# Attention with a router beside it: the router's input transposes take another PSUM bank

## The edit

The router's two input transposes leave the slot bank in u = 2 and become a tenant "x" of the two projection banks, numbered with the projections and put at the end of u = 1. ScalarE copies them out twice, plain into xT and rounded into xT_hi. VectorE makes xT_lo from these two tiles in SBUF, where it read the slot bank. The output product no longer waits for xT_lo. xT shares its storage with hidden. router_silu stands ahead of phi and of the normalisations in u = 3, where it stood behind phi.

```diff
-        xT_hi, xT_lo = sb("xT_hi", [P, BT], FP32R), sb("xT_lo", [P, BT], FP32R)
-        hidden, hidden_t, r1 = sb("hidden", [P, BT]), sb("hidden_t", [P, BT]), sb("r1", [P, BT])
+        xT, xT_hi, xT_lo = sb("xT", [P, BT]), sb("xT_hi", [P, BT], FP32R), sb("xT_lo", [P, BT], FP32R)
+        hidden, hidden_t, r1 = xT, sb("hidden_t", [P, BT]), sb("r1", [P, BT])
...
-            return ([("v", ahead, ((u + 2) // 2) % 2, u % 2)] if ahead < NB else []) + there
+            return (([("v", ahead, ((u + 2) // 2) % 2, u % 2)] if ahead < NB else []) + there
+                    + ([("x", s - 3)] if u == 1 and has_hidden(s) else []))
...
-                    + ["x"] * has_hidden(s) + ["out"] * has_rest(s) + ["hidden"] * has_hidden(s)
+                    + ["out"] * has_rest(s) + ["hidden"] * has_hidden(s)
...
# TensorE, project(what): after the wait for the bank's last but one tenant
+                elif what[0] == "x":
+                    r = what[1]
+                    pe.wait_ge(s_xn, r + 1)
+                    for q in range(BQ):
+                        last = nc.tensor.transpose(bank[:, q * P:(q + 1) * P], xn[:, (r // 2) % RING_XN, 2 * (r % 2) + q, 0:D], k.ident[:, :])
...
-            def router_input(r):
-                for q in range(BQ):
-                    last = nc.tensor.transpose(slot_ps[:, q * P:(q + 1) * P], xn[:, (r // 2) % RING_XN, 2 * (r % 2) + q, 0:D], k.ident[:, :])
-                last.then_inc(s_slot, 1)
...
-                        if has_z(s):
-                            pe.wait_ge(s_z, s + 3)
                         if has_rest(s):
                             pe.wait_ge(s_an, s)
                         else:
+                            pe.wait_ge(s_z, s + 3)
                             pe.wait_ge(s_hT_hi, 2)
...
-                    if u == 2 and has_hidden(s):
-                        if has_rest(s):
-                            pe.wait_ge(s_o, 4 * (s - 1) + 4)
...
-                        pe.wait_ge(s_xn, s - 2)
-                        router_input(s - 3)
...
                     if u == 2 and has_rest(s):
                         pe.wait_ge(s_o, 4 * (s - 1) + 4)
-                        if has_hidden(s):
-                            pe.wait_ge(s_xlo, s - 2)
                         output_product((s - 1) % 2)
...
                         broadcast(3)
+                    if ("x", s - 3) in number and u == 1:
+                        project(("x", s - 3))
...
# ScalarE
+                elif what[0] == "x":
+                    if what[1] >= 1:
+                        act.wait_ge(s_r1, what[1])
+                    A(xT[:, :], bank[:, 0:BT], ACT.Copy).then_inc(s_xhi, 1)
+                    A(xT_hi[:, :], bank[:, 0:BT], ACT.Copy).then_inc(s_proj_out, 1)
...
-                    if u == 2 and has_hidden(s):
-                        act.wait_ge(s_slot, fill(s, "x"))
-                        A(xT_hi[:, :], slot_ps[:, 0:BT], ACT.Copy).then_inc(s_xhi, 1)
...
# VectorE
             def router_low(r):
-                dve.wait_ge(s_xhi, r + 1)
-                tt(xT_lo[:, :], slot_ps[:, 0:BT], xT_hi[:, :].bitcast(FP32), ALU.subtract).then_inc(s_xlo, 1)
+                dve.wait_ge(s_proj_out, number["x", r] + 1)
+                tt(xT_lo[:, :], xT[:, :], xT_hi[:, :].bitcast(FP32), ALU.subtract).then_inc(s_xlo, 1)
...
                     if u == 3 and ahead:
                         hT_low(s + 2)
+                    if u == 3 and has_hidden(s):
+                        router_silu(s - 3)
...
-                    if u == 3 and has_hidden(s):
-                        router_silu(s - 3)
                     if u == 3 and down:
                         normalise_for_router(s - 2)
```

More of the change, by code:

```diff
@@ L880, in projected @@
             ahead = s + (u + 2) // UNITS
-            return ([("v", ahead, ((u + 2) // 2) % 2, u % 2)] if ahead < NB else []) + there
-        number = {what: n for n, what in enumerate(first + [w for g in range(LAST) for w in projected(g)])}
+            return (([("v", ahead, ((u + 2) // 2) % 2, u % 2)] if ahead < NB else []) + there
+                    + ([("x", s - 3)] if u == 1 and has_hidden(s) else []))
         def proj_bank(n):
@@ L913, in placed_in @@
             return (s - 6) // 2 if s % 2 == 0 and 6 <= s <= NB + 4 else None
+        number = {what: n for n, what in enumerate(first + [w for g in range(UNITS * (NB + 5)) for w in projected(g)])}
         def fills(s):
             return (["up2"] * has_down(s) + ["b0", "b1"] * has_rest(s) + ["down"] * has_down(s) + ["b2", "b3"] * has_rest(s)
-                    + ["x"] * has_hidden(s) + ["out"] * has_rest(s) + ["hidden"] * has_hidden(s)
+                    + ["out"] * has_rest(s) + ["hidden"] * has_hidden(s)
                     + ["z_an"] * (has_z(s) or has_rest(s)) + ["up0"] * has_rest(s))
@@ L1175, in _ @@
                             pe.wait_ge(s_a, s)
+                        elif has_down(s):
+                            pe.wait_ge(s_x, s - 1)
+                        else:
+                            pe.wait_ge(s_hidden, 2 * (s - 3))
                         pe.wait_ge(s_xlo, s - 2)
@@ L1263, in _ @@
                         A(num[s % 2][:, u, :], num_ps[:, :], ACT.Copy).then_inc(s_num_out, 1)
+                    if s < NB or u == 1:
                         for what in projected(g):
```

## What the kernel has to compute

```
x = x + 0.5 * moe(layernorm(x))             # 8 experts, the 2 best of a router, silu
x = x + block(layernorm(x))                 # block(y): a = y + linear_attention(ln1(y)), 16 heads; a + gelu(ln2(a) @ Wf1) @ Wf2
x = x + 0.5 * moe(layernorm(x))             # the same router and experts
# moe(h):  logits = silu(h @ rw1 + rb1) @ rw2 + rb2;  h + the sum over the 2 best experts, softmax weights
```

## The kernel as it stood

| | |
|---|---|
| median of three runs | 2175.13 us (2174.01 to 2187.51) |
| profiled execution, own time | 2178.32 us |
| its span | 2176.5 us |
| TensorE busy | 1710.5 us (79%) |
| VectorE busy | 1496.9 us (69%) |
| ScalarE busy | 1058.5 us (49%) |
| GpSimd busy | 940.9 us (43%) |
| mean granted TensorE clock | 0.953 |

### Its profile

How to read it: one execution, slowest core, us unless ns; L and a number is a source line. 1 busy time by engine, 2 the same in 40 slices (tenths; PEclk the granted TensorE clock), 3 DMA queues, 4 the chain that set the end, 5 groups by cost and what they waited for, 6 DMA issues and landing times. The chain is left out here.

```text
span 2176.5 us, 36387 instructions
## 1 busy us (share of the span) xinstructions
PE 1710.5 (79%) x12531; PEld 1385.8 (64%) x12531; DVE 1496.9 (69%) x4213; ACT 1058.5 (49%) x1897; POOL 940.9 (43%) x1071
## 2 busy tenths in 40 slices
PE   3432799993899999989898989989898843999970
PEld 2321577772687777777777777777777642777750
DVE  6663577773787777777787787778787532777753
ACT  1210566663555555545554555555454412666650
POOL 5776255555433244244334434433442240555560
PEclk9999999997999999999999999999999956999995
DMA  5532566761000000000000000000000004666637
GB/s 162 165 138 88 211 237 235 245 223 47 11 11 8 9 18 15 10 18 19 10 17 19 19 8 19 16 13 14 18 19 1 11 28 159 217 228 228 218 133 234
DMA packets 89313, 190.32 MB, mean 87 GB/s; under 512 B 15869, under 2 KB 54442, under 8 KB 78122
## 3 DMA queue, kind: packets, MB, share of 16 engines
q1 hardware_dynamic: 50986, 133.29, 18.0%
q0 software_dynamic: 27392, 46.18, 7.8%
q10 hardware_dynamic: 10752, 8.52, 1.2%
HBM read 131.08 MB, written 56.85 MB: 86 GB/s over the span
## 5 line engine op out<-in xcount | busy, mean ns | idle before, releaser
L511 POOL DMA_INDIRECT expert_rows<-f_rows_out,f_dest x312 | 311.6, 999 | 313.7 <-DVE f_rows_out L729 240.7
L1289 POOL TENSOR_TENSOR at_sc<-at_sc 128x512 f32<-128x512 f32 x128 | 165.6, 1294 | 444.3 <-DVE at_sc L1407 443.9
L436 ACT ACTIVATE f_hid<-f_up_ps,f_w 128x512 f32<-128x512 f32 x312 | 214.6, 688 | 169.3 <-PE f_up_ps L346 146.8
L1399 DVE SCALAR_TENSOR_TENSOR at_qk<-at_exps,at_relus 128x512 f32<-128x512 f32 x256 | 177.2, 693 | 140.9 <-ACT at_relus L1201 140.5
L1407 DVE TENSOR_TENSOR at_sc<-at_s_ps,at_mask 128x384 f32<-128x384 f32 x512 | 251.3, 547 | 1.1 <-PE at_s_ps L1014 1.1
L706 DVE TENSOR_TENSOR f_hid_lo<-f_hid,f_hid_hi 128x512 fp32r<-128x512 f32 x312 | 208.1, 688 | 14.5
L1011 PE MATMUL at_s_ps<-at_qk 64*128 64x256 f32 x1024 | 171.0, 411 | 6.6 <-issue 5.6
L974 PE MATMUL at_slot_ps<-wo,raw 128*128 128x128 f32 x1024 | 129.3, 288 | 54.7 <-DVE at_xT_lo L1453 54.7
L1263 ACT ACTIVATE raw<-at_num_ps 128x512 f32<-128x512 f32 x128 | 76.3, 596 | 195.3 <-PE at_num_ps L1056 185.8
L1051 PE MATMUL at_num_ps<-at_sc,at_vals 128*64 128x256 f32 x1024 | 161.8, 393 | 10.3 <-DVE at_den L1559 5.2
L1200 ACT ACTIVATE at_exps<-at_proj_ps 128x512 f32<-128x512 f32 x253 | 152.3, 602 | 35.5 <-PE at_proj_ps L994 28.6
(11 more groups left out here) (291 smaller groups left out, 4596.7 us busy)
## 6 DMA issues: line engine op xcount, KB each, us to landing
f_w<-split_weights SPq DMA_DIRECT2D x78, 1028.0 KB
f_got<-sent_rows SPq DMA_DIRECT2D x78, 264.0 KB
split_weights<-f_split SPq DMA_DIRECT2D x8, 1024.0 KB
x<-expert_rows POOLq DMA_DIRECT2D x64, 128.0 KB, 3.2
f_w<-expert_rows SPq DMA_DIRECT2D x32, 256.0 KB, 4.0
expert_rows<-f_rows_out,f_dest POOLq DMA_INDIRECT x312
sent_rows<-f_pads ACTq DMA_DIRECT2D x16, 264.0 KB, 2.9
x<-in_L_attn_x SPq DMA_DIRECT2D x16, 256.0 KB, 5.6
```

The lines of the kernel that those rows point to most:

```text
L436: A(hid[:, c, :], up_ps[n % 4][:, :], ACT.Silu, bias=w[:, i % RING_W, 4 * HID + c:4 * HID + c + 1].bitcast(FP32)).then_inc(s_silu, 1)
L511: g.indirect_dma_start(out=k.back[:, :], out_offset=bass.IndirectOffsetOnAxis(dest[:, i % RING_DEST, q:q + 1], 0), in_=rows_out[:, i % RIN ...
L1289: g.tensor_tensor(sc[:, n % RING_SC, :, 3, :], sc[:, n % RING_SC, :, 1, :], sc[:, n % RING_SC, :, 2, :], ALU.add).then_inc(s_sum, 1)
L1399: stt(full, exps[:, p % 2, :], 1.0, relus[:, p % 2, :], ALU.min, ALU.add).then_inc(s_phi, 1)
```

## On the chip

Faster: a run takes 3.2% less time than it did.

The changed kernel takes 2108.94 us (median of four runs, 2096.78 to 2110.78) against 2175.28 us before (median of four). The ratio is 0.9675, with a 95% interval of 0.9638 to 0.9711: about 71 us less by the ratio and 66 by the medians, where 47 were forecast. The profiled execution took 2108.45 us, with a span of 2105.6 us, and the mean granted clock hardly moved (0.954 after 0.953).

A forecast was written before the change was run, and what follows sets the result against it. It took TensorE to set the pace in attention, its output product waiting on VectorE's router subtraction. 54.7 us returned less 7.5 us for the moved transposes gave about 47 us, so 2128 us, range 2108 to 2160.

The forecast's parts named there:

- The main cause: Attention, third unit: TensorE's output product waits for VectorE's router subtraction over a shared slot bank, 54.7 us in 30 steps.
- 54.7 - 7.5, about 47 us: Whole kernel: the returned wait of 54.7 us less 7.5 us for the moved transposes, about 47 us saved.
- That returns up to 54.7 us: Third unit: the output product follows the values with no wait on VectorE, giving back up to 54.7 us.
- a few tenths at the step's end: Fourth unit: the earlier silu saves a few tenths at the step's end; the sum has no term for it.
- The charge for the moved transposes: End of second unit: the transposes wait for the earlier projection's Relu, 0.25 us more per step, 7.5 us in all.
- The fear of the SBUF copies: VectorE's router subtraction: two SBUF operands beside GpSimd's sum could add 1.3 us, mostly fitting ahead of an earlier product.

## Looking back

### Why the direction was right and the size too small

**The main cause, right.** The forecast said that TensorE's output product stood behind VectorE's router subtraction because both used one PSUM bank, 54.7 us in all, and that the change gives this time back. It does. After the change 0.6 us of idle time is left there, and with nothing but that wait put back into the changed kernel it took 2170.95 us where it takes 2108.94: the wait's removal is worth 62 of the 66 us by which the medians differ, and 69 of 73 us from the first output product to the last.

**The sum "54.7 - 7.5, about 47 us" was the step that failed: it held the wait at its idle time alone, put VectorE's stall at nothing, and charged the moved transposes too much.** By the two profiles the wait (54.1 us less), faster matmuls in the product (4.8) and a shorter stall (8.9) make 67.8 of the 70.9 us between the spans. The transposes' longer wait takes about 2 us off; the rest, some 5 us, is not attributed.

**"That returns up to 54.7 us": the wait cost more than its idle time.** Putting the wait back brought 54.0 us of idle time, and besides that the product's matmuls took 134.8 us where they take 124.5, 10.3 us more. In the kernels that keep the wait, some products take 5.3 to 5.45 us, most of them 5.44, and the others 3.81. Five of 5.44 us ran at a mean granted clock of 0.68, between the levels of 1.2 and 2.4 GHz (1.00 is 2.4), and four of the others at 1.00. But for the very last product of a kernel, all products of over 5.3 us stood behind waits of 2.25 to 2.31 us, though not every such wait is followed by one; behind 1.55 to 1.60 us none takes over 3.82 us. In the changed kernel none of the first 31 products takes over 3.84 us, and seven of them show a granted clock of 1.00.

**A stall that the forecast did not see came on top.** GpSimd sends the routed rows in the second half of every other step. In the first unit of the step behind it, VectorE stood idle 1.4 to 2.1 us ahead of the router's logits, while the last of these sends ran and just behind it: 17.8 us in twelve steps before, 8.9 us in five after. With the sends moved a unit earlier, in the kernel before or in the changed one, the stall was gone, so their place is its cause.

**The silu, judged too low.** The forecast gave the earlier silu "a few tenths at the step's end" and no term in the sum. With the router's silu put back to its old place alone, the changed kernel took 2114.58 us, 5.6 us more (13.1 more from the first output product to the last, in one profile of each), and VectorE's stall rose from 8.9 to 17.7 us. It pays this way because the product no longer waits: in the kernel before, the silu's move alone gave a ratio of 0.9965, for the step behind an unstalled one mostly ran its product 1.6 us slower.

**The charge for the moved transposes, too high.** The forecast took off 0.25 us per step, 7.5 us, for their wait on the earlier Relu. They do wait 0.22 us, but in their old place they had waited 0.16 us for VectorE. The difference is 0.06 us per step, about 2 us.

**The fear of the SBUF copies, not borne out.** The forecast thought that the subtraction could stretch by 1.3 us with both operands in SBUF, as a like one takes 1.749 us while GpSimd sums blocks. It takes 0.416 us, against 0.410 us from PSUM. It starts behind VectorE's masking of the scores, 0.17 us ahead of GpSimd's sum; the normalisation that follows it meets the sum and takes 1.40 us, where it took 1.29 before, and where a like pair later in the step, with no sum running, takes 0.60. The Trainium skill, page "SBUF — State Buffer", section "Who interferes with whom", states that a VectorE instruction with two SBUF inputs contends with a GpSimd one that reads SBUF, that a tensor_scalar, as this normalisation is, can contend as well when its operands meet certain conditions, and that the order of issue decides which is blocked. The trace agrees here: 0.42 us for the instruction that started first, 1.40 us for the one behind it. The like subtraction, for the attention input, shows that the start in the trace does not settle it: in a step with sends it started 0.47 us ahead of the sum, with a send under way, and took 2.05 us; in one without, 0.18 us behind the sum's start, it took 1.51. Both ended about 0.3 us behind the sum.

**Open.** Why GpSimd's sends hold VectorE only at some offsets, and why the product's clock falls in one step and not in another after the same idle time of 2.30 us, no run here shows.

### What to carry to other kernels

When two engines pass one PSUM bank back and forth, look for a tenant that another engine reads late and that could live in a bank that is drained anyway: moving it took away a wait of 54 us at the price of one copy on an engine with idle time. Count a wait on TensorE with more than its idle time where the product behind it ran at a low granted clock. Where two delays stand in one loop, measure each with the other taken away: here an edit that saved 1.5 us in one step lost as much in the next as long as the other delay stood.

### What the runs showed that was not expected

- A delay can change place and keep its size. With the sends moved in the kernel before, the steps that hold them fell from 38.2 to 39.0 us to 36.8 us, and the steps behind them rose from 36.6 to 38.2 us, all of it in the output product (146.0 us of busy time against 129.3). VectorE's stall and the product's time above the changed kernel's 124.5 us add up to 19 to 23 us in all four kernels that keep the wait: 17.8 + 4.8 us before, 12.5 + 10.3 with the wait put back into the changed kernel, 9.2 + 10.2 with the silu moved alone, 0 + 21.5 with the sends moved alone. In the changed kernel it is 8.9 + 0, and 0 + 0 with the sends moved there.
- A tensor operation of 0.17 us on VectorE, with one operand in PSUM, was preceded by up to 2.1 us of idle time while GpSimd issued indirect DMAs, and by none at other offsets between the two.
- Two SBUF operands cost VectorE nothing in the router's subtraction, which started 0.17 us ahead of GpSimd's sum: 0.416 us. A like subtraction in the same kernel took 1.744 us on average, and as much as 2.05 us where it too started ahead of the sum but with one of GpSimd's sends under way.
